# The end of an attention stage: the last query unit weighed in one part, tile 70 turned ahead, and a reordered batch norm

## The chip, the cores and the metric

The kernel runs on one Trainium2 chip, on all eight cores, one launch. No data passes between cores: core c makes one half (24 rows) of image c // 2, and repeats what it needs of the other images for the statistics of the batch norm. The time is that of the slowest core, in microseconds (us) on the device. Times of the kernel before: 347.01 us, median of three runs (346.69 to 347.68). Differences under about 0.3% of it can't be told from no change.

## The reference, cut to what matters

```python
# first layer: non-local attention, then a batch norm over all four images, plus the input
g_x     = maxpool2x2(conv1x1(x, Wg, bg)).reshape(B, Ci, -1)       # B, Ci, H, W = 4, 64, 48, 48
phi_x   = maxpool2x2(conv1x1(x, Wp, bp)).reshape(B, Ci, -1)       # 576 keys
theta_x = conv1x1(x, Wt, bt).reshape(B, Ci, -1)                   # 2304 queries an image
a = softmax(einsum('bcn,bcm->bnm', theta_x, phi_x), axis=-1)
y = einsum('bnm,bcm->bcn', a, g_x).reshape(B, Ci, H, Wd)
x = batchnorm_train(conv1x1(y, Ww, bw), gamma, beta) + x          # mean, var over (0, 2, 3)
# second layer: deformable 3x3 convolution
om     = conv3x3(x, w_off, b_off)                                 # 18 offsets and 9 masks a pixel
mask   = sigmoid(om[:, 18:])
cols   = bilinear_gather(x, py, px) * mask                        # 9 taps, each from 4 neighbours
out    = relu(bn(einsum('bckhw,ock->bohw', cols, w) + b))
```

The batch norm needs the mean and variance of all queries of all images, so no row of the first layer's result exists before the last query has been attended. Everything of the second layer comes behind it.

## The kernel before, in words

**Attention.** The queries of the four images are cut into 24 units (`UNITS`) of 384, and each unit into three tiles of 128 (72 tiles, `TILES`). For a tile TensorE (PE) makes the scores (L493, `scores`), VectorE (DVE) their negated maximum (L1027, `row_max`), ScalarE (ACT) the exponentials (L798, `exp`) with their sum, DVE the reciprocal of the sum (L1035), GpSimd (POOL) the division (L1272, `normalize`). PE then turns the tile's five key blocks by transposes (L501, `turn`), in two parts of two and three blocks (`KEY_PARTS`), each part in a bank of the accumulators `ps`. ACT copies a part, rounded, into `e_hi` (L810, `high_parts`), DVE puts the rest in `e_lo` (L1045, `low_parts`). For a whole unit PE then weighs (L566, `weigh`): 14 matmuls (`TERMS`), nine that read `e_hi` and five that read `e_lo`, all added up in one bank (`Y_BANK`; for the last unit a bank that scores have left). DVE takes the unit's statistics from that bank (L1054, `unit_stats`).

**Order on PE around the change.** It is written out by hand in the loop over `n` at the end of the attention: in step `n` the five transposes of tile `n` stand between a third of the matmuls of the unit before. A unit's first matmul waits for the statistics of the unit before (`stat_done`), since both use one bank, and in the last two steps no scores are left to fill that wait. The last unit (23, tiles 69 to 71) is weighed in two parts, columns 0 to 255 and then 256 to 383. `bank_left` makes a transpose wait until DVE has read what was in its bank (`low_done`).

**Batch norm.** Behind the last statistics DVE aggregates them (L1100), makes both variances (L1101 for the second layer, L1102 for the first), the shifted mean (L1104); ACT takes the roots (L858); DVE makes the reciprocal (L1106), two steps of a correction (L1108, L1109), the scale (L1110) and the shift (L1113). In this helper, `step`, each instruction waits for its own end before the next one is issued. Behind its root ACT loads the table of the sigmoid (`preload`, L740: the table load and one activation of one column).

**Second layer.** ACT scales rows in place, five pieces (L865, `affine`); DVE adds the input (L1125, `residual`), and the last piece is POOL's. PE fills its idle time by `stay_warm` (L610, five matmuls that give nothing), then turns the rows into a table of pixels in six groups (L627, `table_group`), with the convolution of the offsets (L650) between. ACT and DVE copy each group out of the accumulators (L872 and L1132, `copy_table`), SyncE (SP) stores it (L400). When all six have landed, POOL gathers the neighbours of each pixel and tap by 81 indirect transfers (L1321); DVE multiplies them by their weights (L1226) and adds corners (L1234, L1239), PE turns them (L677) and convolves (L686).

## Time and profile before

| | us |
|---|---|
| median of three runs | 347.01 |
| lowest, highest run | 346.69, 347.68 |
| profiled execution, its own time | 344.32 |
| its span on the slowest core (core 4) | 342.5 |
| spans of all eight cores | 338.8 to 342.5 |

The profiled execution took 2.7 us less than the median run, and its own time is 1.8 us above the span of its slowest core. The profile gives one core's span, from its first instruction to its last; a start is in us from the first, and a row of a timeline gives start, duration, engine, line, operation, tiles and count, with the engine's idle time before it in brackets and what ended it. The duration of a merged row runs from the start of its first instruction to the end of its last; matmuls overlap, so the step from one to the next is shorter than one lasts.

### The profile page before, as it was taken

The numbers are of one execution on the slowest core, as the hardware profiler recorded it, in microseconds if no ns is written. First come the engines' busy times: TensorE is split into PE (matmuls) and PEld (weight loads), VectorE is DVE, ScalarE is ACT, GpSimd is POOL, SyncE is SP. The second block draws the span as 40 slices with busy tenths as digits, with TensorE's granted clock in tenths as the row PEclk, the third lists the DMA queues.
The fourth block names the chain that finished last, engine by engine and source line by source line (L and its number), as shares of the span: only waits on it lengthen the run. The fifth ranks groups of instructions, "written<-read, shape, count | busy, mean of one in ns | idle before, by whom it ended". The sixth has DMA issues, their size and how long they took to land.

```text
span 342.5 us, 4935 instructions; the slowest of 8 cores (338.8 to 342.5 us)
## 1 busy us (share of the span) xinstructions
PE 261.4 (76%) x1521; PEld 213.5 (62%) x1521; DVE 271.7 (79%) x580; ACT 189.6 (55%) x474; POOL 179.7 (52%) x184
## 2 busy tenths in 40 slices
PE   1899999999999999999999998934312652127556
PEld 0467988999888998889998866313101331114356
DVE  0579999899998999999999566867998556856864
ACT  1378799877897768878888472011122223322454
POOL 5246257432365332234344022877878787877870
PEclk9999999999999999999999999985555686557878
DMA  7446010000100001000000034567565656566571
GB/s 182 131 141 230 2 34 2 3 0 4 34 0 2 0 3 26 12 0 2 1 3 0 2 135 166 176 181 191 152 182 151 170 168 189 174 187 178 168 222 57
DMA packets 10113, 31.34 MB, mean 92 GB/s; under 512 B 1719, under 2 KB 2664, under 8 KB 10088
## 3 DMA queue, kind: packets, MB, share of 16 engines
q0 software_dynamic: 6480, 21.24, 21.4%
q1 hardware_dynamic: 3608, 9.80, 9.3%
q8 instruction: 12, 0.20, 0.2%
q14 instruction: 13, 0.11, 0.1%
HBM read 27.02 MB, written 3.13 MB: 88 GB/s over the span
## 4 chain that ended last, share of the span: by engine, by line
PE 44%; POOL 28%; issue 10%; DVE 9%; DMA 4%; ACT 4%; POOLq 0%; SPq 0%; DVEq 0%; ACTq 0%
POOL patch L1321 28%; PE ps L566 15%; PE ps L501 9%; PE ps L493 9%; DMA x_own<-in_x 2%; DVE e_lo L1045 2%; PE ps L432 2%; PE ps L627 2%; DVE nmax L1027 2%; PE ps L473 1%; PE ps L419 1%; PE ps L434 1%; PE ps L433 1%; DVE theta L975 1%; DMA patch<-patch_table,idx 1%
## 5 line engine op out<-in xcount | busy, mean ns | idle before, releaser
L1321 POOL DMA_INDIRECT patch<-patch_table,idx x81 | 97.4, 1202 | 33.6 <-issue 24.4
L1272 POOL TENSOR_SCALAR a_sb<-e_sb,rden 128x640 f32<-128x640 f32 x72 | 58.0, 806 | 90.6 <-DVE rden L1035 90.5
L810 ACT ACTIVATE e_hi<-ps 128x256 fp32r<-128x256 f32 (+1 forms) x144 | 60.2, 438 | 24.5 <-PE ps L501 21.4
L1045 DVE TENSOR_TENSOR e_lo<-ps,e_hi 128x256 fp32r<-128x256 f32 (+1 forms) x144 | 65.7, 482 | 6.6 <-ACT e_hi L810 4.8
L501 PE MATMUL ps<-w,a_sb 128*128 128x128 f32 x360 | 67.4, 274 | 0.5 <-DVE e_lo L1045 0.4
L677 PE MATMUL ps<-w,samp 128*128 128x128 f32 x81 | 22.1, 401 | 59.7 <-DVE samp L1239 59.6
L1226 DVE TENSOR_TENSOR patch<-patch,wts 128x512 f32<-128x512 f32 (+2 forms) x29 | 39.2, 1351 | 24.6 <-DMA patch<-patch_table,idx 24.6
L677 PEld LDWEIGHTS ps<-w,samp 128*128 128x128 f32 x81 | 13.8, 199 | 68.7 <-DVE samp L1239 68.0
L1027 DVE TENSOR_REDUCE nmax<-ps 128x1 f32<-128x576 f32 x72 | 53.9, 749 | 0.9 <-PE ps L493 0.4
L798 ACT ACTIVATE e_sb<-ps,nmax 128x576 f32<-128x576 f32 x72 | 53.2, 739 | 2.5 <-DVE nmax L1027 2.4
L493 PE MATMUL ps<-phi,theta 128*128 128x288 f32 x288 | 53.1, 306 | 0.3 <-DVE theta L975 0.2
L898 ACT ACTIVATE patch<-patch,wts 128x128 f32<-128x128 f32 x64 | 20.4, 390 | 59.0 <-DMA patch<-patch_table,idx 59.0
L501 PEld LDWEIGHTS ps<-w,a_sb 128*128 128x128 f32 x360 | 45.9, 140 | 5.9 <-issue 2.9
L566 PE MATMUL ps<-e_hi,gw_hi 128*128 128x384 f32 (+2 forms) x125 | 45.5, 367 | 1.2 <-DVE stats L1054 1.1
L493 PEld LDWEIGHTS ps<-phi,theta 128*128 128x128 f32 x288 | 43.0, 188 | 2.5 <-DVE theta L975 0.8
L566 PE MATMUL ps<-e_hi,gw_lo 128*128 128x384 f32 (+2 forms) x100 | 35.0, 353 | 0.0
L686 PE MATMUL ps<-cols,wd 128*128 128x128 f32 (+1 forms) x90 | 27.6, 456 | 6.5 <-ACT cols L909 6.5
L566 PE MATMUL ps<-e_lo,gw_hi 128*128 128x384 f32 (+2 forms) x125 | 31.2, 349 | 0.0
L1234 DVE TENSOR_TENSOR sides<-patch 128x1024 f32<-128x1024 f32 (+2 forms) x29 | 26.2, 903 | 4.8 <-ACT patch L898 1.5
L1278 POOL TENSOR_TENSOR x_lo<-x_rest,x_hi 128x384 fp32r<-128x384 f32 x18 | 18.1, 1005 | 16.7 <-ACT x_hi L780 16.4
L566 PEld LDWEIGHTS ps<-e_hi,gw_hi 128*128 128x128 f32 x125 | 23.5, 188 | 3.5 <-ACT e_hi L810 1.3
L686 PEld LDWEIGHTS ps<-cols,wd 128*128 128x128 f32 x90 | 17.6, 252 | 12.7 <-issue 6.7
(108 smaller groups left out, 374.5 us busy)
## 6 DMA issues: line engine op xcount, KB each, us to landing
x_rest<-in_x SPq DMA_DIRECT2D x6, 576.0 KB, 9.4
patch<-patch_table,idx POOLq DMA_INDIRECT x81, 3.8
patch_table<-stage SPq DMA_DIRECT2D x3, 384.0 KB, 2.5
patch_table<-stage SPq DMA_DIRECT2D x2, 512.0 KB, 2.7
phi<-phi SPq DMA_DIRECT2D x3, 288.0 KB, 3.0
x_own<-in_x SPq DMA_DIRECT2D x1, 576.0 KB, 9.0
wd<-in_w_conv SPq DMA_DIRECT2D x1, 576.0 KB, 9.0
x_own<-in_x SPq DMA_DIRECT2D x1, 384.0 KB, 7.3
```

The source lines that it names most:

```text
L493: return pe.matmul(ps[:, F_BANK[n % 2] + h, 0:MH], theta[:, u, c * CH:(c + 1) * CH], phi[:, u // UPI, part, h * MH:(h + 1) * MH], start=(p ...
L501: return pe.transpose(ps[:, turned_bank(n, part), col:col + CH], a_sb[:, n % 4, at:at + CH], ident)
L566: mm = pe.matmul(attended(u)[:, c0 * CH:c1 * CH], w[:, u // UPI, k, :], e[:, u % 2, k, c0 * CH:c1 * CH], start=(i == 0), stop=(i == len(TE ...
L677: tr = pe.transpose(ps[:, col_bank(n, i), (k - k0) * CH:(k - k0 + 1) * CH], samp[:, n % NCH, k, :], ident)
L686: mm = pe.matmul(ps[:, bank, span], wd[:, k, :], cols[:, u % 2, k, span], start=(k == 0), stop=(k == KK - 1))
L798: act.activation(e_sb[:, n % 4, :].rearrange("p (h m) -> p h m", h=2), ps[:, F_BANK[n % 2]:F_BANK[n % 2] + 2, 0:MH], ACT.Exp, bias=nmax[:, ...
L810: act.activation(e_hi[:, u % 2, k0:k1, span], ps[:, turned_bank(n, part), 0:(k1 - k0) * CH].rearrange("p (k n) -> p k n", n=CH), ACT.Copy) ...
L1027: dve.tensor_reduce(nmax[:, n % 4:n % 4 + 1], ps[:, F_BANK[n % 2]:F_BANK[n % 2] + 2, 0:MH], AX.XY, ALU.max, negate=True).then_inc(nmax_rea ...
L1045: dve.tensor_tensor(e_lo[:, u % 2, k0:k1, span], ps[:, turned_bank(n, part), 0:(k1 - k0) * CH].rearrange("p (k n) -> p k n", n=CH), e_hi[: ...
L1226: dve.tensor_tensor(products, products, wts[:, t0:t0 + 4 * taps].unsqueeze(2).to_broadcast([CH, 4 * taps, C]), ALU.mult)\
L1272: pool.tensor_scalar(a_sb[:, n % 4, :].rearrange("p (h m) -> p h m", h=2), with_twin(e_sb[:, n % 4, :]), rden[:, n % 4:n % 4 + 1], 0.0, AL ...
L1321: pool.indirect_dma_start(patch[:, n % NCH, k].rearrange("p j o -> p (j o)"), None, patches, bass.IndirectOffsetOnAxis(ap=idx[:, n * KK + ...
```

## The change

PE: the loop over `n` ends two steps earlier. Behind it stand the five transposes of tile 70, five matmuls of unit 22 (the first third), the five transposes of tile 71, the other nine of unit 22, and the 14 of unit 23 at full width. Three of the four parts of these two tiles go to banks that the scores have left, so these transposes wait for exponentials that are over, not for DVE.

DVE: the second layer's variance is made ahead of the wait for the last statistics. One correction step is folded into a product `half_rs` = -0.5 * rs * gamma, so that scale = (nw2 - 3) * half_rs; the step before it is issued without a wait for its end.

ACT: the sigmoid's table is loaded behind the five `affine` pieces and three table copies, not ahead of them.

```diff
+        FREE = (F_BANK[(TILES - 2) % 2] + 1, F_BANK[(TILES - 1) % 2], F_BANK[(TILES - 1) % 2] + 1)
+        LATE_BANKS = {(TILES - 2, 1): FREE[0], (TILES - 1, 0): FREE[1], (TILES - 1, 1): FREE[2]}
+
         def turned_bank(n, part):
+            if (n, part) in LATE_BANKS:
+                return LATE_BANKS[n, part]
...
             def bank_left(n, part):
+                if (n, part) in LATE_BANKS:
+                    pe.wait_ge(exp_done, n + 1)
+                    return
...
-            for n in range(TILES):
+            for n in range(TILES - 2):
...
-            weigh(UNITS - 2, (NCH - 1) * third, len(TERMS))
-
-            weigh(UNITS - 1, 0, len(TERMS), 0, NCH - 1)
-            weigh(UNITS - 1, 0, len(TERMS), NCH - 1)
+
+            for k in range(MK):
+                turn_key_block(TILES - 2, k)
+            weigh(UNITS - 2, 0, third)
+            for k in range(MK):
+                turn_key_block(TILES - 1, k)
+            weigh(UNITS - 2, third, len(TERMS))
+            weigh(UNITS - 1, 0, len(TERMS))
...
             act.activation(sd2[:, :], var2[:, :], ACT.Sqrt).then_inc(sd_ready, 1)
-            preload(ACT.Sigmoid, 2)
             act.wait_ge(bn_step, BN0_STEPS)
...
                 affine(g)
                 if g >= 2:
                     copy_table(g - 2)
+            preload(ACT.Sigmoid, 2)
             for g in range(NGRP - 3, NGRP):
                 copy_table(g)
...
             unit_stats(UNITS - 2)
+            step(dve.tensor_scalar(var2[:, 1:2], pcol(P_RVAR), EPS, None, ALU.add), wait=False)
             unit_stats(UNITS - 1)
...
             step(dve.bn_aggr(mv[:, :], stats[:, :, :]))
-            step(dve.tensor_scalar(var2[:, 1:2], pcol(P_RVAR), EPS, None, ALU.add))
             step(dve.tensor_scalar(var2[:, 0:1], mv[:, 1:2], EPS, None, ALU.add))
...
-            step(dve.scalar_tensor_tensor(nw2[:, 0:1], rs2[:, 0:1], rs2[:, 0:1], var2[:, 0:1], ALU.mult, ALU.mult))
-            step(dve.tensor_scalar(nw2[:, 0:1], nw2[:, 0:1], -0.5, 1.5, ALU.mult, ALU.add))
-            dve.scalar_tensor_tensor(bn0[:, 0:1], rs2[:, 0:1], nw2[:, 0:1], pcol(P_GAMMA0), ALU.mult, ALU.mult)\
-                .then_inc(bn_scale, 1)
+            step(dve.scalar_tensor_tensor(nw2[:, 0:1], rs2[:, 0:1], rs2[:, 0:1], var2[:, 0:1], ALU.mult, ALU.mult), wait=False)
+            step(dve.scalar_tensor_tensor(half_rs[:, :], rs2[:, 0:1], -0.5, pcol(P_GAMMA0), ALU.mult, ALU.mult))
+            dve.scalar_tensor_tensor(bn0[:, 0:1], nw2[:, 0:1], -3.0, half_rs[:, :], ALU.add, ALU.mult).then_inc(bn_scale, 1)
             dve.wait_ge(bn_scale, 1)
```

Where the order moves. First PE, from the last matmuls of unit 21 on, before the change (L566 is `weigh`, L501 a transpose; `e_hi` and `gw_hi` belong to unit 22 from the third row on):

```order
L566 MATMUL ps<-e_lo,gw_hi 128x384 x4
L501 MATMUL ps<-w,a_sb 128x128 x5
L566 MATMUL ps<-e_hi,gw_hi 128x384
L566 MATMUL ps<-e_hi,gw_lo 128x384
L566 MATMUL ps<-e_hi,gw_hi 128x384
L501 MATMUL ps<-w,a_sb 128x128
L566 MATMUL ps<-e_hi,gw_lo 128x384
L501 MATMUL ps<-w,a_sb 128x128
```

and the same place in the change, where L575 is `weigh` and L507 a transpose:

```order
L575 MATMUL ps<-e_lo,gw_hi 128x384 x4
L507 MATMUL ps<-w,a_sb 128x128 x10
L575 MATMUL ps<-e_hi,gw_hi 128x384
L575 MATMUL ps<-e_hi,gw_lo 128x384
L575 MATMUL ps<-e_hi,gw_hi 128x384
L575 MATMUL ps<-e_hi,gw_lo 128x384
L575 MATMUL ps<-e_hi,gw_hi 128x384
L507 MATMUL ps<-w,a_sb 128x128 x5
```

The transposes of tile 70 now stand ahead of unit 22's first matmul, which is the one that waits for statistics, and those of tile 71 stand nine matmuls of unit 22 ahead of unit 23.

Then DVE from the last low parts on, before the change (`var` is the tile of the variances, `nw` that of the correction):

```order
L1045 TENSOR_TENSOR e_lo<-ps,e_hi 128x3x128
L1054 BN_STATS stats<-ps 128x6 x2
L1100 BN_AGGR mv<-stats 128x2
L1101 TENSOR_SCALAR var<-w 128x1
L1102 TENSOR_SCALAR var<-mv 128x1
L1104 TENSOR_SCALAR mean_b<-mv,w 128x1
L1106 RECIPROCAL rs<-sd 128x1
L1108 SCALAR_TENSOR_TENSOR nw<-rs,var 128x1
L1109 TENSOR_SCALAR nw<-nw 128x1
L1110 SCALAR_TENSOR_TENSOR bn<-rs,nw,w 128x1
L1113 SCALAR_TENSOR_TENSOR bn<-mean_b,bn,w 128x1
```

and in the change:

```order
L1067 BN_STATS stats<-ps 128x6
L1111 TENSOR_SCALAR var<-w 128x1
L1067 BN_STATS stats<-ps 128x6
L1114 BN_AGGR mv<-stats 128x2
L1115 TENSOR_SCALAR var<-mv 128x1
L1117 TENSOR_SCALAR mean_b<-mv,w 128x1
L1119 RECIPROCAL rs<-sd 128x1
L1121 SCALAR_TENSOR_TENSOR nw<-rs,var 128x1
L1122 SCALAR_TENSOR_TENSOR half_rs<-rs,w 128x1
L1123 SCALAR_TENSOR_TENSOR bn<-nw,half_rs 128x1
L1125 SCALAR_TENSOR_TENSOR bn<-mean_b,bn,w 128x1
```

The chain behind the aggregate has one instruction less, and `half_rs` doesn't read `nw`.

Last ACT from its root on, in the change (L753 is `preload`, L877 `affine`, L884 `copy_table`); before, the two rows of the sigmoid's load stood directly behind the root:

```order
L871 ACTIVATE sd<-var 128x2
L877 ACTIVATE xp<-xp,bn 128x7x48
L877 ACTIVATE xp<-xp,bn 128x8x48
L877 ACTIVATE xp<-xp,bn 128x10x48
L884 ACTIVATE stage<-ps 128x2x128
L877 ACTIVATE xp<-xp,bn 128x10x48
L884 ACTIVATE stage<-ps 128x3x128
L877 ACTIVATE xp<-xp,bn 128x8x48
L884 ACTIVATE stage<-ps 128x4x128
L753 ACT_TABLE_LOAD
L753 ACTIVATE unused<-w 128x1
L884 ACTIVATE stage<-ps 128x4x128
```

The load moved past five `affine` pieces and three table copies, and the fourth copy stands behind it.

## Rows read from the trace of the kernel before

**Rows 1.** The page: its first line, and the chain that ended last by engine.

```profile
span 342.5 us, 4935 instructions; the slowest of 8 cores (338.8 to 342.5 us)
...
PE 44%; POOL 28%; issue 10%; DVE 9%; DMA 4%; ACT 4%; POOLq 0%; SPq 0%; DVEq 0%; ACTq 0%
```

**Rows 2.** Stretches of core 4: busy us of PE, PEld, DVE, ACT, POOL; clock, DMA share, GB/s.

```profile
199.50:207.50 8.00, 7.97 (x62) 6.69 (x62) 5.02 (x10) 4.41 (x9) 2.14 (x2) 1.00 0.59 231
...
334.00:338.00 4.00, 4.00 (x25) 4.00 (x24) 3.37 (x6) 2.53 (x8) 0.00 (x0) 0.61 0.23 73
```

**Rows 3.** Timeline of PE, core 4, from 180 us to 207 us.

```profile
180.51 0.86 PE L566 MATMUL ps<-e_lo,gw_hi 128*128 128x384 f32 x4
...
186.39 0.71 PE L501 MATMUL ps<-w,a_sb 128*128 128x128 f32 x5
187.58 0.41 PE L566 MATMUL ps<-e_hi,gw_hi 128*128 128x384 f32 x1 [0.49 <-DVE stats L1054]
187.83 0.34 PE L566 MATMUL ps<-e_hi,gw_lo 128*128 128x384 f32 x1
...
191.21 0.28 PE L566 MATMUL ps<-e_hi,gw_hi 128*128 128x256 f32 x1
...
194.39 4.51 PE L610 MATMUL ps<-x_own,w 128*128 128x512 f32 x10
199.50 2.47 PE L627 MATMUL ps<-w,xp 128*128 128x128 f32 x18 [0.61 <-DVE xp L1125]
...
206.51 0.96 PE L627 MATMUL ps<-w,xp 128*128 128x128 f32 x6
```

**Rows 4.** Timeline of DVE, core 4, about the end of the attention.

```profile
185.93 1.04 DVE L1045 TENSOR_TENSOR e_lo<-ps,e_hi 128x256 fp32r<-128x256 f32 x2 [0.18 <-ACT e_hi L810]
186.88 0.55 DVE L1054 BATCH_NORM_STATS2 stats<-ps 128x6 f32<-128x384 f32 x1
...
194.59 0.57 DVE L1054 BATCH_NORM_STATS2 stats<-ps 128x6 f32<-128x384 f32 x1 [2.32 <-PE ps L566]
...
196.03 0.15 DVE L1101 TENSOR_SCALAR var<-w 128x1 f32<-128x1 f32 x1
196.22 0.15 DVE L1102 TENSOR_SCALAR var<-mv 128x1 f32<-128x1 f32 x1
...
196.91 0.22 DVE L1108 SCALAR_TENSOR_TENSOR nw<-rs,var 128x1 f32<-128x1 f32 x1
...
197.60 0.22 DVE L1113 SCALAR_TENSOR_TENSOR bn<-mean_b,bn,w 128x1 f32<-128x1 f32 x1
```

**Rows 5.** Timeline of DVE later on: two instructions of which the first isn't waited for.

```profile
210.92 0.18 DVE L1200 SCALAR_TENSOR_TENSOR in_lo<-flo,inside 128x18 f32<-128x18 f32 x1
211.02 0.17 DVE L1202 SCALAR_TENSOR_TENSOR in_hi<-flo,inside 128x18 f32<-128x18 f32 x1
```

**Rows 6.** Timeline of ACT, core 4, 190 us to 204 us.

```profile
190.27 0.94 ACT L810 ACTIVATE e_hi<-ps 128x256 fp32r<-128x256 f32 x2 [0.48 <-PE ps L501]
...
196.40 0.20 ACT L858 ACTIVATE sd<-var 128x2 f32<-128x2 f32 x1 [3.68 <-DVE var L1102]
196.62 1.28 ACT L740 ACT_TABLE_LOAD   x1
...
198.03 1.94 ACT L865 ACTIVATE xp<-xp,bn 128x336 f32<-128x336 f32 x3
...
203.70 0.60 ACT L872 ACTIVATE stage<-ps 128x512 f32<-128x512 f32 x1 [1.17 <-PE ps L627]
```

**Rows 7.** Timeline of POOL, core 4: the last division, and a gather that was held.

```profile
187.59 0.80 POOL L1272 TENSOR_SCALAR a_sb<-e_sb,rden 128x640 f32<-128x640 f32 x1 [0.95 <-DVE rden L1035]
...
242.31 2.62 POOL L1321 DMA_INDIRECT patch<-patch_table,idx  x1 [0.31 <-issue]
```

**Rows 8.** Timeline of DVE beside that gather, and the page's group of all gathers.

```profile
241.82 2.29 DVE L1226 TENSOR_TENSOR patch<-patch,wts 128x2048 f32<-128x2048 f32 x1
...
L1321 POOL DMA_INDIRECT patch<-patch_table,idx x81 | 97.4, 1202 | 33.6 <-issue 24.4
```

More of the change, by code:

```diff
@@ L135, in deformable_nonlocal @@
         nw2 = sb("nw2", [C, 2])
+        half_rs = sb("half_rs", [C, 1])
         bn0 = sb("bn0", [C, 2])
@@ L1083, in _, with step, pcol @@
                     unit_stats(u)
+            steps = [0]
+            def step(ins, wait=True):
+                steps[0] += 1
+                ins.then_inc(bn_step, 1)
+                if wait:
+                    dve.wait_ge(bn_step, steps[0])
+            def pcol(k):
+                return par[:, k:k + 1]
             low_parts(TILES - 1)
             unit_stats(UNITS - 2)
+            step(dve.tensor_scalar(var2[:, 1:2], pcol(P_RVAR), EPS, None, ALU.add), wait=False)
             unit_stats(UNITS - 1)
-            steps = [0]
-            def step(ins):
-                steps[0] += 1
-                ins.then_inc(bn_step, 1)
-                dve.wait_ge(bn_step, steps[0])
-            def pcol(k):
-                return par[:, k:k + 1]
             dve.wait_ge(stat_done, UNITS)
             step(dve.bn_aggr(mv[:, :], stats[:, :, :]))
-            step(dve.tensor_scalar(var2[:, 1:2], pcol(P_RVAR), EPS, None, ALU.add))
             step(dve.tensor_scalar(var2[:, 0:1], mv[:, 1:2], EPS, None, ALU.add))
```

## Prediction, made before the changed kernel was run

> **What bounds the kernel now.** I read the spans of the cores first, then the chain that ended last, then the busy time by stretch, then the timelines of the engines around the change. The chain [rows 1] has two long parts: PE until the attention ends, and POOL, whose 81 gathers lead to the end. Between them lies a passage in which one engine waits for the next, and the change works in that passage alone. In it the reader is to see five points. PE stands still for 0.49 us ahead of unit 22's first matmul, until the statistics are out of its bank [rows 3]. From there it works without a gap to 194.39 us, where `stay_warm` begins [rows 3]. The statistics of the last unit start at 194.59 [rows 4], and no row of the second layer can come before them. From then to PE's first table transpose at 199.50 [rows 3] all is a chain of small steps, and PE's padding ends 0.61 us before that. From 199.50 to 207.50 PE is the bound, 7.97 of 8.00 us busy at a granted clock of 1.00 [rows 2]; its last group is copied and stored, and the first gather follows. So whatever the passage gains up to 199.50 should move the gathers, and the end, by as much.
>
> **PE, one step at a time.** Four matmuls of full width last 0.86 us and one 0.34, so the step is (0.86 - 0.34) / 3 = 0.173 us. From 187.58 to 191.21 PE issued 14 of them and ten transposes: 3.63 - 14 x 0.173 = 1.21 us, 0.121 each [rows 3].
> Now the new order. Tile 70's transposes follow tile 69's, which start at 186.39 and need five steps, so PE could go on at 186.99. The first part goes to a bank that DVE has to leave: the low part that it waits for ends at 185.93 + 1.04 = 186.97. PE followed DVE's statistics (end 186.88 + 0.55 = 187.43) by 0.15 [rows 3, 4], so I let the transposes start at 187.12. They end five steps later, at 187.72. The statistics are out by then, and the gap is filled.
> Unit 22's 14 matmuls and tile 71's five transposes take 2.42 + 0.60 = 3.02 us, to 190.74. Unit 23 then needs 14 x 0.173 = 2.42 us, where its two parts took 194.39 - 191.21 = 3.18. It ends at 193.16, against 194.39: 1.23 us less. The last matmul is wider than before and ends a little later, by some 0.06 (0.34 against 0.28, the row of a narrower one); that leaves **1.17 us**.
> What must be ready: tile 71's division ends at 187.59 + 0.80 = 188.39, with 0.15 behind it 188.54, and PE asks for it at 187.72 + 5 x 0.173 = 188.59 [rows 7]. The margin is 0.05 us, and a miss costs its own size. ACT's copies of tile 71 take 0.94 us [rows 6] from about 189.0 and are through at about 190.0, ahead of 190.74. DVE's low parts (1.04) follow to about 190.5; they are asked for nine matmuls later, at 192.3.
> Both ends of this term: if the unit in one part alone gains, 3.18 - 2.42 - 0.06 = 0.70; if PE needs none of the 0.15 behind DVE, 1.30.
>
> **DVE.** The second variance leaves the chain: 196.22 - 196.03 = **0.19 us** [rows 4]. It now lies in the wait for the last statistics, which was 2.32 us long [rows 4] and still lasts over 1 us; were that wait gone, it would cost its 0.19 again. From the correction's first step to the shift lie 197.60 - 196.91 = 0.69 us [rows 4], three waited steps: two of three operands, and one with constants like the variance's, which takes 0.19. So a waited step of three operands takes (0.69 - 0.19) / 2 = 0.25. Now there are three of three operands, but the first isn't waited for. The nearest pair of that kind stands 0.10 apart [rows 5]. So 0.10 + 0.25 + 0.25 = 0.60 and a gain of **0.09**; with the first step at its full 0.25 it is a loss of 0.06. I take 0.09, since both instructions of the pair are of the same operation as here.
>
> **ACT.** The shift ends at 197.60 + 0.22 = 197.82 [rows 4], and the first `affine` starts at 198.03 [rows 6], held by the sigmoid's load. ACT's root began at 196.40, 0.03 us behind the variance's end at 196.22 + 0.15 [rows 4, 6], so the load holds the chain for 198.03 - 197.85 = **0.18 us**. The load itself began right behind the root, so with it left in place the second variance would still give its 0.19, and the 0.09 of the joined steps would be lost. The terms belong together: 0.46 with the load moved, 0.19 without, and that is the lower end.
> At its new place the load stands behind the third copy and ahead of the fourth, which waited 1.17 us for PE [rows 6]. Load and dummy held ACT 198.03 - 196.62 = 1.41 us, so the fourth copy starts some 0.24 later. PE asks for it ahead of its last group, at 206.51, and the copy ended at 203.70 + 0.60 = 204.30 [rows 3, 6]: 2.2 us of cover. If that were gone, the 0.24 would be paid. The store of that group waits for DVE's copy too, which comes later than ACT's.
>
> **The sum.** 1.17 + 0.19 + 0.09 + 0.18 = **1.63 us**. `stay_warm` takes 4.51 us from its start [rows 3] and would end at 193.16 + 4.51 = 197.67; the table's first rows are then due at 199.50 - 1.63 = 197.87, so the padding doesn't become the bound, by 0.2 us. The profiled execution took 344.32 us for its span of 342.5; it would take 342.69. The runs have a median of 347.01, 2.7 us more, and I take the same 1.63 from it: **345.4 us**, 0.47% less.
>
> **The rivals.**
> *A late tile 71.* PE's margin to the division is 0.05 us, and ACT and DVE hand each other the last parts with 0.7 us to spare. If one of these is late by 0.5 us, only 0.7 us of PE's term is left: 0.70 + 0.46 = 1.16 off, 345.9. For it speaks how tight the division is; against it, that a miss there costs only what it misses by. 0.10.
> *The sigmoid's load doesn't hold, or the chain doesn't shorten.* If `affine` can't start before 198.03 less PE's gain, for a reason that the profile doesn't show, 1.17 are left: 345.8. Against it: nothing but the load lies between 197.82 and 198.03. 0.06.
> *The gathers fall differently.* A gather lasted 2.62 us that began at 242.31, inside a DVE product that ran from 241.82 for 2.29 us, and it ended 0.82 us after that product [rows 7, 8]; the mean of 81 is 1.20. So a gather that starts inside a product is held until the product ends, and one such catch costs about 2.62 - 1.20 = 1.42 us. If two more gathers are caught on the slowest core, the end comes 2.84 - 1.63 = 1.21 us later than before: 348.2. It decides from two catches on; one leaves 346.8. Against it: both engines get their work from the same first gather, and the whole stage moves together, so the pattern should stay. Spans of 338.8 to 342.5 us on eight cores with one program [rows 1] show that such patterns do vary, to either side. 0.06 for slower, and as much for a like gain.
> The Trainium skill, SBUF — State Buffer, section Who interferes with whom, says that a pair of ports which DVE and GpSimd share is an exclusive lock, and that the one who issues first keeps it for the whole instruction. The held gather agrees with that in its start and end, 0.82 us behind the product. By that rule a catch would cost up to the whole product, 2.29 us here, and two of them on the slowest core would end at 345.4 + 4.6 = 350.0.
> *The clock near the end.* PE ran from 334 to 338 us, all 4.00 us busy, at a granted clock of 0.61 [rows 2], so it changed between 1.2 and 2.4 GHz there. If the change's shift moves that point, the last convolutions gain or lose some tenths; at full clock that stretch would have had 4.00 x 0.61 = 2.4 us of work. I give it no case of its own and widen the range by it, 0.5 us to each side.
>
> **How the numbers follow.** The forecast has 0.72, the late tile 0.10, the chain that doesn't shorten 0.06, gathers slower 0.06, gathers faster 0.06. The range starts from 345.4 with the ends of PE's term (0.70 to 1.30 in place of 1.17, so 345.3 to 345.9), takes in the second rival (345.8), and 0.5 us on each side for the end's clock, and as much again below for gathers that fall better: 344.3 to 346.4. About 0.3%, 1.04 us, is what a measurement can tell from no change, so faster means below 345.97. The forecast and the better gathers lie below it nearly always (0.72 and 0.06), the late tile and the unshortened chain about half (0.08 of 0.16); less some 0.09 of the forecast's weight for the runs' own scatter of 1 us: 0.77 faster. Slower takes 0.04 of the two extra catches' 0.06; the other 0.02, the 0.08 and the 0.09 make 0.19 for no change.
>
> **What would show it.** In the profile of the changed kernel: no idle time of PE ahead of unit 22, the stretch from there to `stay_warm` about 5.4 us (14 + 14 matmuls and five transposes), the last statistics about 1.2 us earlier than 194.59 against the same core's transposes of tile 69; from the last statistics' start to PE's first table transpose 4.45 us, not 4.91; the first `affine` 0.03 to 0.1 us behind the shift; the fourth copy right behind the load; and the gathers' group at about 97 us busy, as now [rows 8]. An idle PE ahead of tile 71, an `affine` that starts late, or gathers busy for more than 1 us longer would make the forecast wrong, each at its own step.

## The result, and the profile after

The changed kernel takes 345.54 us (median of 11 runs), the one before 347.68 us in the runs beside it (11): the ratio is 0.9937, with a 95% interval of 0.9911 to 0.9963. It is faster by 0.63%, between 0.4 and 0.9%. A run in which the cores of one die (0 to 3, or 4 to 7) fall behind the other's at a lower granted clock counts in no ratio and no interval here: that leaves out one of the eleven runs before, two of the eleven of the change, four of the seven of experiment 11, and all of experiments 9, 10 and 12, which therefore have no ratio. The one profiled execution doesn't show this: it took 345.26 us for a span of 343.4, against [rows 1]. So the passage is read in place, on every core, and not from the end of the span.

The page of the changed kernel: its first line, the chain by engine, and the group of all gathers (line, engine, operation, count | busy us, mean ns | idle before, releaser).

```profile
span 343.4 us, 4905 instructions; the slowest of 8 cores (337.6 to 343.4 us)
...
PE 45%; POOL 25%; issue 11%; DVE 8%; ACT 5%; DMA 4%; POOLq 1%; SPq 0%; DVEq 0%; ACTq 0%
...
L1333 POOL DMA_INDIRECT patch<-patch_table,idx x81 | 101.8, 1257 | 30.6 <-issue 21.6
```

The chain has its two long parts as before. The gathers of this core (1) are busy for 101.8 us, 4.4 more than those of the core in [rows 8]; on core 1 itself they were busy for 100.3 before.

Timeline of PE on core 1 of the changed kernel (start us, us, engine, line, operation, count, [idle before <-releaser]).

```profile
186.58 0.95 PE L575 MATMUL ps<-e_lo,gw_hi 128*128 128x384 f32 x4
187.37 1.45 PE L507 MATMUL ps<-w,a_sb 128*128 128x128 f32 x10
188.58 0.43 PE L575 MATMUL ps<-e_hi,gw_hi 128*128 128x384 f32 x1
...
189.54 0.71 PE L507 MATMUL ps<-w,a_sb 128*128 128x128 f32 x5
...
193.22 1.03 PE L575 MATMUL ps<-e_lo,gw_hi 128*128 128x384 f32 x5
194.09 4.45 PE L623 MATMUL ps<-x_own,w 128*128 128x512 f32 x10
198.68 2.47 PE L640 MATMUL ps<-w,xp 128*128 128x128 f32 x18
...
205.68 0.96 PE L640 MATMUL ps<-w,xp 128*128 128x128 f32 x6
```

Ten transposes stand in one row at 187.37 (tiles 69 and 70), unit 22 follows 1.21 us later with nothing in brackets, so the idle 0.49 of [rows 3] is gone; no bracket stands ahead of tile 71 (189.54) either. On none of the eight cores is PE idle for more than 0.02 us from tile 69 to the padding. From unit 22 to the padding PE works for 194.09 - 188.58 = 5.51 us.

Timeline of DVE on the same core, about the batch norm.

```profile
192.34 0.14 DVE L1111 TENSOR_SCALAR var<-w 128x1 f32<-128x1 f32 x1
194.28 0.56 DVE L1067 BATCH_NORM_STATS2 stats<-ps 128x6 f32<-128x384 f32 x1 [1.81 <-PE ps L575]
...
195.72 0.15 DVE L1115 TENSOR_SCALAR var<-mv 128x1 f32<-128x1 f32 x1
...
196.41 0.22 DVE L1121 SCALAR_TENSOR_TENSOR nw<-rs,var 128x1 f32<-128x1 f32 x1
196.55 0.15 DVE L1122 SCALAR_TENSOR_TENSOR half_rs<-rs,w 128x1 f32<-128x1 f32 x1
196.74 0.16 DVE L1123 SCALAR_TENSOR_TENSOR bn<-nw,half_rs 128x1 f32<-128x1 f32 x1
196.93 0.22 DVE L1125 SCALAR_TENSOR_TENSOR bn<-mean_b,bn,w 128x1 f32<-128x1 f32 x1
```

The second variance (192.34) lies in the wait for the last unit, which still lasts 1.81 us. From the correction's first step to the shift there are 196.93 - 196.41 = 0.52 us, 0.69 in [rows 4].

Timeline of ACT on the same core.

```profile
195.91 0.20 ACT L871 ACTIVATE sd<-var 128x2 f32<-128x2 f32 x1 [3.61 <-DVE var L1115]
197.19 1.95 ACT L877 ACTIVATE xp<-xp,bn 128x336 f32<-128x336 f32 x3 [1.07 <-DVE bn L1125]
...
201.72 1.28 ACT L753 ACT_TABLE_LOAD   x1
203.02 0.20 ACT L753 ACTIVATE unused<-w 128x1 f32<-128x1 f32 x1
203.13 0.58 ACT L884 ACTIVATE stage<-ps 128x512 f32<-128x512 f32 x1
```

The first `affine` now waits for the shift and starts 0.04 us behind its end (196.93 + 0.22). The load stands ahead of the fourth copy, which follows it at once and is done at 203.71, 1.97 us ahead of PE's last group (205.68).

Two stretches of this core that answer to those of [rows 2], with the same columns.

```profile
198.60:206.60 8.00, 7.92 (x62) 6.72 (x62) 5.10 (x10) 5.78 (x11) 2.14 (x2) 1.00 0.58 227
334.00:338.00 4.00, 3.70 (x25) 3.33 (x23) 2.82 (x6) 2.97 (x10) 0.00 (x0) 0.83 0.39 123
```

The table's stretch is as full and as fast as before (PE 7.92 of 8.00 us, clock 1.00); ACT's 5.78 holds the load.

The same four distances were read on all eight cores of every kernel: the start of tile 69's transposes, of the last unit's statistics, of the first table transposes, of the first gather. The table holds the medians over the cores in us; the cores of one kernel differ by up to 0.04 in the first two rows and by up to 0.25 in the third (0.4 and 1.2 in the columns of experiments 6 and 7).

| | before | changed | 1 PE only | 2 small steps only | 3 two parts | 5 behind root | 6 three loads | 7 no padding | 8 seven |
|---|---|---|---|---|---|---|---|---|---|
| tile 69 to statistics | 8.21 | 6.92 | 6.92 | 8.21 | 7.67 | 6.91 | 6.92 | 6.92 | 6.92 |
| statistics to table | 4.91 | 4.40 | 4.92 | 4.40 | 4.40 | 4.73 | 4.40 | 4.40 | 5.81 |
| table to first gather | 11.93 | 11.92 | 11.92 | 11.97 | 12.03 | 12.02 | 13.80 | 13.88 | 11.77 |
| tile 69 to first gather | 25.05 | 23.25 | 23.76 | 24.57 | 24.10 | 23.66 | 25.12 | 25.21 | 24.50 |

The first gather comes 25.05 - 23.25 = 1.80 us earlier against tile 69: 1.29 up to the statistics, from PE, and 0.52 from there to the table, from the small steps (the rows are rounded one by one). The measured medians differ by 2.1 us and the interval allows 1.3 to 3.1; so what follows the first gather took back some 0.5 us of the 1.80 at most.

Where it went in the profiled execution is seen on core 1, whose span grew from 341.4 to 343.4. Tile 69 came 2.16 us later (187.37 against 185.21: the core's start, which the change doesn't touch; over the eight cores of either run it lies between 184.0 and 187.4). The passage took 1.83 less, the gathers from first to last 123.38 in place of 121.86, 1.52 more, and the rest 0.15 more. The sum is 2.0. Over the cores, the gathers' stretch was 119.5 to 122.6 us before and 119.7 to 125.7 now.

### The profile page after: what moved, and what is told of

It is laid out like the page before. It is cut to its first block, busy times and chain, and to the rows that moved or that the text cites. A ratio compares the mean times of both kernels' runs of the same rounds, so it can differ in the third digit from the quotient of the medians.

```text
span 343.4 us, 4905 instructions; the slowest of 8 cores (337.6 to 343.4 us)
## 1 busy us (share of the span) xinstructions
PE 259.4 (76%) x1507; PEld 210.6 (61%) x1507; DVE 270.6 (79%) x580; ACT 188.4 (55%) x474; POOL 183.8 (54%) x184
## 4 chain that ended last, share of the span: by engine, by line
PE 45%; POOL 25%; issue 11%; DVE 8%; ACT 5%; DMA 4%; POOLq 1%; SPq 0%; DVEq 0%; ACTq 0%
POOL patch L1333 25%; PE ps L575 15%; PE ps L507 10%; PE ps L499 9%; DMA x_own<-in_x 2%; DVE e_lo L1058 2%; PE ps L425 2%; PE ps L438 2%; PE ps L640 2%; ACT patch L910 2%; DVE nmax L1040 1%; PE ps L479 1%; PE ps L440 1%; PE ps L439 1%; DVE theta L988 1%
## 5 line engine op out<-in xcount | busy, mean ns | idle before, releaser
L1333 POOL DMA_INDIRECT patch<-patch_table,idx x81 | 101.8, 1257 | 30.6 <-issue 21.6
L690 PE MATMUL ps<-w,samp 128*128 128x128 f32 x81 | 21.1, 385 | 62.6 <-DVE samp L1251 60.4
L507 PE MATMUL ps<-w,a_sb 128*128 128x128 f32 x360 | 66.8, 274 | 0.5 <-DVE e_lo L1058 0.4
L690 PEld LDWEIGHTS ps<-w,samp 128*128 128x128 f32 x81 | 13.0, 190 | 71.8 <-DVE samp L1251 68.1
L507 PEld LDWEIGHTS ps<-w,a_sb 128*128 128x128 f32 x360 | 45.7, 140 | 6.3 <-issue 3.2
L575 PE MATMUL ps<-e_hi,gw_hi 128*128 128x384 f32 x120 | 44.8, 373 | 0.7 <-DVE stats L1067 0.6
L575 PE MATMUL ps<-e_hi,gw_lo 128*128 128x384 f32 x96 | 34.3, 357 | 0.0
L699 PE MATMUL ps<-cols,wd 128*128 128x128 f32 (+1 forms) x90 | 26.8, 439 | 7.7 <-ACT cols L921 6.3
L575 PE MATMUL ps<-e_lo,gw_hi 128*128 128x384 f32 x120 | 30.5, 354 | 0.0
L1246 DVE TENSOR_TENSOR sides<-patch 128x1024 f32<-128x1024 f32 (+2 forms) x29 | 26.2, 903 | 5.1 <-ACT patch L910 1.3
L699 PEld LDWEIGHTS ps<-cols,wd 128*128 128x128 f32 x90 | 16.4, 235 | 14.2 <-issue 8.0
L575 PEld LDWEIGHTS ps<-e_hi,gw_hi 128*128 128x128 f32 x120 | 22.5, 188 | 2.8 <-issue 1.0
```

Of the source, the lines that this page charges most:

```text
L507: return pe.transpose(ps[:, turned_bank(n, part), col:col + CH], a_sb[:, n % 4, at:at + CH], ident)
L575: mm = pe.matmul(attended(u)[:, c0 * CH:c1 * CH], w[:, u // UPI, k, :], e[:, u % 2, k, c0 * CH:c1 * CH], start=(i == 0), stop=(i == len(TE ...
L690: tr = pe.transpose(ps[:, col_bank(n, i), (k - k0) * CH:(k - k0 + 1) * CH], samp[:, n % NCH, k, :], ident)
L699: mm = pe.matmul(ps[:, bank, span], wd[:, k, :], cols[:, u % 2, k, span], start=(k == 0), stop=(k == KK - 1))
L1333: pool.indirect_dma_start(patch[:, n % NCH, k].rearrange("p j o -> p (j o)"), None, patches, bass.IndirectOffsetOnAxis(ap=idx[:, n * KK + ...
```

## The experiments

Each has the changed kernel as its base, but the first, which has the kernel before. One profiled execution says nothing about a time to 1 us, for the reason above; so what counts in the first eight is the table, and in the last four the gathers' stretch (from the first one's start to the last one's end) and their busy time.

**1 and 2. Each half alone.** `pe_only` keeps the new order on PE, with the batch norm and the load as before; that is PE's part of the diff above, put into the kernel before. `small_steps_only` has the rest without PE's order; its edit of the changed kernel, cut:

```diff
-        FREE = (F_BANK[(TILES - 2) % 2] + 1, F_BANK[(TILES - 1) % 2], F_BANK[(TILES - 1) % 2] + 1)
-        LATE_BANKS = {(TILES - 2, 1): FREE[0], (TILES - 1, 0): FREE[1], (TILES - 1, 1): FREE[2]}
+        LATE_BANKS = {}
...
-            for n in range(TILES - 2):
+            for n in range(TILES):
...
-            weigh(UNITS - 1, 0, len(TERMS))
+            weigh(UNITS - 2, (NCH - 1) * third, len(TERMS))
+
+            weigh(UNITS - 1, 0, len(TERMS), 0, NCH - 1)
+            weigh(UNITS - 1, 0, len(TERMS), NCH - 1)
```

> The change's order on PE alone; DVE's small steps and the place of the sigmoid's table as before. Theory (the parts act one behind the other and add up): from the start of tile 69's transposes to the last statistics 6.91 us as in the changed kernel (8.21 before), from there to the first affine 3.44 as before (2.91 in the change), first table transpose to first gather 11.9; the first gather 1.3 us earlier than before, the time about 1.3 us or 0.4% below the kernel before. Rival (PE's gain is passed on only because the small steps behind it got shorter too; alone it is lost in a wait): 3.44 grows by up to 1.3 and the first gather stays.

> DVE's small steps and the later table load alone; PE's order and banks as before. Theory: 8.21 us to the last statistics as before, 2.91 from there to the first affine, so the first gather 0.53 us earlier than before and the time 0.5 us or 0.15% lower, which the runs can't tell from no change. Rival (padding on PE, 4.5 us, then ends later than the rows are ready): the first table transpose is held to 4.75 us behind the last statistics, and only 0.2 of the 0.53 arrives.

In place 1.29 us came from PE's order and 0.48 from the small steps; together 1.77, and both at once gave 1.80. So they add up. The times don't resolve the halves: ratios 0.998 (0.9945 to 1.0015) and 1.0023 (0.9982 to 1.0065), where 1.3 of 347 us is 0.37% and 0.5 is 0.14%.

**3. The last unit in two parts again**, tile 70 still ahead.

```diff
-            weigh(UNITS - 1, 0, len(TERMS))
+            weigh(UNITS - 1, 0, len(TERMS), 0, NCH - 1)
+            weigh(UNITS - 1, 0, len(TERMS), NCH - 1)
```

> The changed kernel with its last unit weighed in two parts again (columns 0 to 255, then 256 to 383). Theory (the 14 wide matmuls save 0.75 us of issue and give 0.06 back by a longer last one): from tile 69's transposes to the last statistics 6.91 + 0.70 = 7.6 us. Rival (the order of the transposes makes all of the gain, and the width nothing): 6.9 us.

7.67 against 6.92: the full width is worth 0.75 us, and by difference the new order of the transposes the other 0.54.

**4. The late tiles' banks in turn**, as `bank_left` would have it.

```diff
-        FREE = (F_BANK[(TILES - 2) % 2] + 1, F_BANK[(TILES - 1) % 2], F_BANK[(TILES - 1) % 2] + 1)
-        LATE_BANKS = {(TILES - 2, 1): FREE[0], (TILES - 1, 0): FREE[1], (TILES - 1, 1): FREE[2]}
+        LATE_BANKS = {}
```

> The changed kernel with the banks of tiles 70 and 71 as before, so their transposes wait for DVE's low parts. Theory (the banks that scores have left are what lets the transposes stand together): the second part of tile 70 waits for the low part of tile 69, which DVE ends about 1.5 us behind the start of tile 69's transposes; PE's first matmul of unit 22 starts about 0.8 us later than in the change, 7.7 us to the last statistics. Rival (DVE leaves the banks in time anyway): 6.9 us.

Timeline of PE, core 0 of this kernel.

```profile
186.63 1.13 PE L506 MATMUL ps<-w,a_sb 128*128 128x128 f32 x7
188.20 0.55 PE L506 MATMUL ps<-w,a_sb 128*128 128x128 f32 x3 [0.43 <-DVE e_lo L1057]
188.50 0.43 PE L574 MATMUL ps<-e_hi,gw_hi 128*128 128x384 f32 x1
```

The first seven transposes run through, then PE stands still for DVE's low part. The last statistics start at 194.21 on this core, 7.58 behind tile 69 in place of 6.92: 0.66 us, half of PE's term, hangs on banks that nobody has to leave. That is no third share beside the 0.75 and 0.54: it is more than the 0.54, so without the free banks the new order would lose all that it gains.

**5. The load back behind the root.**

```diff
             act.activation(sd2[:, :], var2[:, :], ACT.Sqrt).then_inc(sd_ready, 1)
+            preload(ACT.Sigmoid, 2)
             act.wait_ge(bn_step, BN0_STEPS)
...
-            preload(ACT.Sigmoid, 2)
             for g in range(NGRP - 3, NGRP):
```

> The changed kernel with the sigmoid's table loaded behind the root again, ahead of the affine pieces. Theory (the load starts right behind the root, holds ACT for 1.41 us and then holds the first affine, not DVE): last statistics to first affine 1.63 + 0.20 + 0.02 + 1.41 = 3.26 us, not 2.91; the first gather 0.35 us later. Rival (the shift from DVE is what the affine waits for, the load lies beside it): 2.9 us.

4.73 in place of 4.40: moving the load is worth 0.33, since the chain got shorter than the load by what the joined steps gained. The forecast's order (0.19 without the load moved, all of it with it) holds: 4.914 - 4.729 = 0.19.

**6. Two further loads behind the moved one**, to use up its cover.

```diff
-        unused = sb("unused", [C, 3])
+        unused = sb("unused", [C, 5])
...
             preload(ACT.Sigmoid, 2)
+            preload(ACT.Exp, 3)
+            preload(ACT.Sigmoid, 4)
```

> The changed kernel with three table loads in the place of one (sigmoid, exponential, sigmoid, each with its activation of one column), ahead of the fourth table copy. Theory (the load is hidden up to a cover of 2.0 us, the time from the end of the fourth copy, 203.71, to PE's last group, 205.68): 2 x 1.41 = 2.82 us more, so the copy ends 0.85 us too late; PE's last group and the first gather come about 0.9 us later, first table transpose to first gather 12.8 us, not 11.9. Rival (ACT's copies have no cover, each load counts in full): 14.7. Other rival (the copy is not waited for there at all): 11.9.

Core 0 of this kernel: timeline of ACT, then of PE, then two pieces of its chain of waits.

```profile
199.15 1.28 ACT L753 ACT_TABLE_LOAD   x1
...
202.15 1.28 ACT L753 ACT_TABLE_LOAD   x1
...
203.55 0.96 ACT L884 ACTIVATE stage<-ps 128x512 f32<-128x512 f32 x2
```

```profile
204.28 0.93 PE L640 MATMUL ps<-w,xp 128*128 128x128 f32 x6 [1.11 <-ACT stage L884]
```

```profile
205.25 0.57 DVE stage L1146
...
205.88 3.32 DMA patch_table<-stage
```

A load with its activation of one column takes 1.50 here, so 3.0 came on top of a cover of 1.97, and PE waited 1.11 of it. That step was as expected. But the table took 13.80, 1.88 more than in the changed kernel. The last store lasted 3.32 us, against 2.38 on this core of the changed kernel: the last three stores were issued within 1.72 us (204.16 to 205.88), where the changed kernel has 3.18 between them (203.08 to 206.26), and from 206 to 208 us the DMA share was 1.01, against 0.62. So the late copy on ACT cost twice here, first at PE and then on the queue of the stores. My expectation had only the first.

**7 and 8. The padding left out, or seven in place of five**, by the number in `stay_warm(5)`; without it the line is gone. It computes nothing that is used.

> The changed kernel without the five padding matmuls of PE behind the last unit. Theory A (the padding's only work is to keep the granted clock, and 4.6 us without it lower the clock): last statistics to first table transpose 4.4 us as now, but the granted clock falls to the lower level in the table's stretch, which is 8 us of PE at full clock, so first table transpose to first gather grows by 1 to 8 us. Theory B (the clock stays): 11.9 us as now, and the padding could go.

> The changed kernel with seven padding matmuls in place of five. Theory (with five, the padding ends 0.1 to 0.2 us before the rows are ready, so it is one step from being the bound): two more of 0.87 us each hold the first table transpose by 1.74 less that margin, last statistics to first table transpose 5.9 to 6.1 us, not 4.40. Rival (PE takes the transposes in between as soon as they are ready): 4.4.

Without padding the statistics-to-table distance stays at 4.40, so the padding isn't the bound. With seven it is 5.81: the row of seven lasts 6.17 us on core 1 and that of five 4.45, so 1.72 were added, of which 1.41 show, and the margin was 0.31 and not 0.2. But without it the table's stretch costs 1.4 to 2.6 us more (13.3 to 14.5 by core). Core 0 without padding: timeline of PE, then stretches (busy us of PE, PEld, DVE, ACT, POOL; granted clock, DMA share, GB/s).

```profile
192.38 1.03 PE L575 MATMUL ps<-e_lo,gw_hi 128*128 128x384 f32 x5
197.85 3.88 PE L639 MATMUL ps<-w,xp 128*128 128x128 f32 x18 [4.43 <-DVE xp L1136]
```

```profile
196.00:198.00 2.00, 0.15 (x1) 0.18 (x2) 1.16 (x6) 1.65 (x3) 0.00 (x0) 1.00 0.00 0
198.00:200.00 2.00, 2.00 (x11) 2.00 (x12) 1.75 (x4) 1.78 (x5) 1.41 (x2) 0.50 0.00 0
200.00:202.00 2.00, 2.00 (x12) 1.79 (x11) 1.98 (x4) 1.57 (x4) 0.30 (x1) 0.64 0.35 131
```

After 4.43 idle us PE ran at a granted clock of 0.50, which is 1.2 GHz, and its 18 transposes took 3.88 us in place of 2.47. The change's gain would be spent without the padding, which the change left as it was.

**9. DVE's products left out but for one element**, to price what holds the gathers; its output is not the layer's.

```diff
-                dve.tensor_tensor(products, products,
-                                  wts[:, t0:t0 + 4 * taps].unsqueeze(2).to_broadcast([CH, 4 * taps, C]), ALU.mult)\
-                    .then_inc(corner_step, 1)
+                dve.tensor_tensor(products[:, 0:1, 0:1], products[:, 0:1, 0:1],
+                                  wts[:, t0:t0 + 1].unsqueeze(2), ALU.mult).then_inc(corner_step, 1)
```

> The changed kernel without DVE's products of the gathered corners and their weights (one element of each is multiplied; ACT's share of the products, the adds and all that follows stay; the output is not the layer's). It measures what the products cost the gathers. Theory (a gather that starts inside a product is held to its end, and nothing else holds gathers): the gathers' group falls from 98 to 102 us busy to about 81 x 0.95 = 77 to 80, and from the first gather's start to the last one's end from 119.7 to 125.7 us on the eight cores to 100 to 104, with a spread under 2 us. Rival (the adds hold gathers as well; by the Trainium skill, SBUF — State Buffer, Who interferes with whom, a DVE instruction with two SBUF inputs contends with a GpSimd instruction that reads SBUF): still over 88 us busy, and a spread over 2 us.

On cores 4 to 7 the gathers' stretch fell to 104.1 to 106.1 us and their busy time to 79.9 to 82.7, a little more than expected (100 to 104 and 77 to 80), because one part of my theory was wrong: the adds hold gathers too. (On cores 0 to 3 they were 113.8 to 116.6 and 83.7 to 86.2.) Core 4 of this kernel, timeline of DVE and then of POOL.

```profile
216.80 1.22 DVE L1245 TENSOR_TENSOR sides<-patch 128x1024 f32<-128x1024 f32 x1
```

```profile
217.71 1.13 POOL L1332 DMA_INDIRECT patch<-patch_table,idx  x1 [0.30 <-issue]
```

The gather ended at 218.84, 0.82 behind the add's end at 218.02; its neighbours took 0.95. With this I read all gathers of the changed kernel: of the 325 that began inside a product or the first add of its corners (`sides`) with over 0.16 us of it left, 319 ended 0.80 to 0.84 behind its end. The other six began within 0.04 us of the product's own start, slipped ahead and took 0.95. Gathers that began in no instruction of DVE took 0.95 (their median). By core the products' share of the held time is 18 to 23 us and the adds' 1.5 to 2.7. The kernel's time was 348.23 us (three runs) against 347.33: cores 4 to 7 were done after 322.7 to 324.9 us, and cores 0 to 3 after 339.1 to 345.3.

**10. ACT scales two of four taps** in place of one, so that DVE's products get shorter.

```diff
-            return 1 if n >= 2 and k1 - k0 > 1 else 0
+            return (k1 - k0) // 2 if n >= 2 else 0
```

> The changed kernel with ACT multiplying half of each group's taps from the third chunk on (two of four, where it had one), so that DVE's products there are 1.2 us long in place of 1.75. Theory (shorter products hold fewer gathers, for less): 14 products shorter by 0.55 us, each of which holds at most one gather, so the gathers' group loses 4 to 7 us busy and the time falls by 3 to 7 us, to 339 to 343 (ratio to the kernel before 0.975 to 0.99). Rival (ACT, with 2.6 us more in each group, becomes the late one for the adds, and the buffers come free later): no gain, or slower.

A miss: 356.51 us (8 runs) against 347.33. Cores 4 to 7 came out at 328.1 to 333.2 us, with the gathers' busy time 4.5 to 11.9 us a core below the changed kernel's, 8.4 on average, where I expected 4 to 7. But cores 0 and 2 took 344 and 342, and cores 1 and 3 took 354.6; on core 1 ACT stood still for 23 us. With the products left out (9) it had been the same two groups of cores.

**11 and 12. The same products, cut by taps**, in halves (11) or one tap at a time (12), with ACT's work unchanged. The edit of 11; 12 has `cut = 4`.

```diff
-                dve.tensor_tensor(products, products,
-                                  wts[:, t0:t0 + 4 * taps].unsqueeze(2).to_broadcast([CH, 4 * taps, C]), ALU.mult)\
-                    .then_inc(corner_step, 1)
+                cut = 4 * -(-taps // 2)
+                for s0 in range(0, 4 * taps, cut):
+                    s1 = min(s0 + cut, 4 * taps)
+                    a = dve.tensor_tensor(products[:, s0:s1], products[:, s0:s1],
+                                          wts[:, t0 + s0:t0 + s1].unsqueeze(2).to_broadcast([CH, s1 - s0, C]), ALU.mult)
+                a.then_inc(corner_step, 1)
```

> Each product of DVE is cut into two instructions by taps, nothing else: the same products, 128x1024 at most in place of 128x2048. In the kernel before and the changed one a gather that starts inside a product ends 0.82 us after it: some 25 of 81 gathers per core, and 18.4 to 22.7 us of a core's 97 to 102 us of gathers; 81 unheld ones take 77. Theory A, a gather that waits gets in where one DVE instruction ends: what is left of a product when a gather starts falls to about half, so the gathers' busy time falls by about 10 us to 88 to 91 and their stage from 120 to 126 us to 110 to 115, with up to 3 us more of DVE (0.15 for each further instruction). Theory B, DVE's next instruction gets in first and the gather waits for both: busy 98 to 102 and the stage 120 to 127, as in the changed kernel. Theory C, on cores 0 to 3 ACT stands still as it did with the products left out and with two taps on ACT: their spans come out over 10 us longer than those of cores 4 to 7, though ACT has no more work than before. Time: A without C 334 to 338 us, A with C 345 to 357, B 345 to 348.

> Each product of DVE is cut into one instruction for each tap, 128x512 and 0.68 us each, nothing else: 65 instructions in place of 29, some 5 us more of DVE. Theory A, a gather that waits gets in where one DVE instruction ends: at most 0.68 is left of a product when a gather starts, so the held time falls from 18 to 23 us to 5 to 8, the gathers' busy time to 83 to 87 us and their stage to 105 to 111. Theory B, the gather waits for the whole row of instructions: busy 98 to 105, stage 121 to 130. Theory C, on cores 0 to 3 ACT stands still as in the two runs before: spans over 10 us longer than those of cores 4 to 7. Time: A without C 329 to 335 us, A with C 345 to 357, B 346 to 352.

The hold went as theory A has it: held by products 7.5 to 10.6 us a core in halves, and 3.3 to 4.8 by taps on cores 4 to 7 (18 to 23 before). The adds took some of it over, 7 to 9 us in halves and 5 to 7 by taps; so the gathers' busy time on cores 4 to 7 came down to 92.7 to 95.8 and 85.8 to 88.0, not to 88 to 91 and 83 to 87. There the gathers' stretch was 115 to 120 us in halves, where I had 110 to 115, and 109.4 to 111.4 by taps, at the upper end of 105 to 111; the spans were 333.7 to 338.7 and 327.0 to 329.2. And theory C held in part. In halves, cores 0 to 3 took 336.6, 349.1, 343.6 and 347.6, so only cores 1 and 3 lie over 10 us above all of cores 4 to 7; by taps all four do, with 349.1 to 360.5. The kernels are slower: 352.65 us with a ratio of 1.0151 (1.0087 to 1.0214), and 362.82 us (8 runs) against 346.9, above every range that I had given.

Rows of PE and ACT in the kernel cut by taps, core 1 and then core 4.

```profile
222.82 0.25 PE L663 MATMUL ps<-halo,wo 128*27 128x48 f32 x2
217.69 0.57 ACT L891 ACTIVATE om_sb<-ps,w 27x384 f32<-27x384 f32 x1 [5.92 <-PE ps L663]
249.18 0.57 ACT L891 ACTIVATE om_sb<-ps,w 27x384 f32<-27x384 f32 x1 [30.92 <-remote]
```

```profile
221.92 0.25 PE L663 MATMUL ps<-halo,wo 128*27 128x48 f32 x2
216.38 0.57 ACT L891 ACTIVATE om_sb<-ps,w 27x384 f32<-27x384 f32 x1 [5.51 <-PE ps L663]
222.21 0.57 ACT L891 ACTIVATE om_sb<-ps,w 27x384 f32<-27x384 f32 x1 [5.25 <-PE ps L663]
```

The same two copies of the offsets stand 5.8 us apart on core 4 and 31.5 on core 1. The second waits for one thing, PE's signal that the last matmuls of the convolution are done. On core 4 these end at 222.17 and the signal stands in the trace at 222.18. On core 1 they end at 223.07, and the signal stands there at 249.16, 26.1 us later. Three further signals of PE on core 1, for matmuls that the trace ends between 223.66 and 228.95, come within 0.19 us of that one. So what ACT stood still for was PE's signal. The ends of matmuls are modelled, so the trace can't tell late work from a late signal; it does show that only gather packets moved on this core's DMA queues from 218 to 249 us, so no transfer of code that the trace holds ended the wait. What delayed PE's signals is open.

## Why the prediction came out as it did, point by point

**The end.** Forecast 345.4, measured 345.54; the gain in place is 1.80 us where the sum had 1.63. That the two medians lie so close is partly luck: the forecast took its 1.63 from 347.01, and in the runs beside the change the kernel before had 347.68. The difference of the medians is no proof of the sum either: runs scatter by more than that.

**PE, 1.17.** Measured 1.29, next to the upper end of 1.30 that I had named. The term was mis-sized in three places. The first is the 0.15 behind DVE, which I took from PE's start after the statistics [rows 3, 4]. On core 1 the low part that the sixth transpose waits for ended 0.57 us behind the start of tile 69's transposes:

```profile
186.89 1.05 DVE L1058 TENSOR_TENSOR e_lo<-ps,e_hi 128x256 fp32r<-128x256 f32 x2 [0.19 <-ACT e_hi L823]
```

The sixth transpose was due at 0.60, so the hand-over took no more than 0.04, and the ten took 1.21 us where the sum had 1.33. The second is the stretch from unit 22 to the padding: 5.51 us where the sum had 2.42 + 0.60 + 2.42 = 5.44. The third is the 0.06 for a wider last matmul, which didn't occur. The last row of the kernel before (core 4) is this:

```profile
193.83 0.72 PE L566 MATMUL ps<-e_lo,gw_hi 128*128 128x128 f32 x5
```

It ends at 194.55, 0.16 us behind the start of the padding; in the change the last row ends at 193.22 + 1.03 = 194.25, again 0.16 behind it. Experiment 3 agrees with that, 0.75 for the width where I had 0.70. Together +0.12, -0.07 and +0.06 make the difference of 0.12 to within 0.01. Tile 71 was in time, with no bracket ahead of it.

**Second variance, 0.19.** Measured alone in experiment 5: 0.19. Its cover, the wait for the last statistics, is 1.81 us long.

**Joined steps, 0.09.** Mis-sized: from first step to shift 0.52 in place of 0.69, a gain of 0.17. I had 0.10 + 0.25 + 0.25 from start to start; measured are 0.14 + 0.19 + 0.19. The pair cost a little more, but the two waited steps take 0.15 and 0.16 us each, not the 0.22 of three operands [rows 4]. That goes with their scalar, which is a constant, as in the variance's step.

**The load, 0.18.** Right as a step. First `affine` at 0.04 behind the shift, inside the 0.03 to 0.1 that I gave. From the statistics to the table 4.40, where I had 4.45. Of its cover 1.97 is left, the 2.2 less the 0.24 by which I had the fourth copy start later. What it costs when the cover is gone I had put at the excess alone; experiment 6 shows that the last store adds to it.

**The padding.** I had it end 0.2 ahead of the table; the margin is 0.31 by experiment 8, still no bound.

**The rivals.** *A late tile 71* and *the load doesn't hold* didn't occur. *The gathers fall differently* did: cores 0, 1 and 2 of the profiled execution had gathers 1.5 to 3.4 us longer, core 3 2.0 shorter. With one profile of each kernel this can't be told from scatter to either side, which the spans of [rows 1] had suggested, and it was enough to hide the whole gain in that one execution. What I had reckoned as a catch of 1.42 was sized by the one long gather in [rows 7], against a mean that holds had already raised; against an unheld 0.95 it was 1.67. And catches are no rare event: in the changed kernel 25 to 27 gathers of a core begin inside a product, and each is held for 0.7 to 0.9 us on average. They are part of every core's 97 to 102 us in either kernel. I said that gathers busy for more than 1 us longer would make the forecast wrong; on the slowest core they were 4.4 longer than in [rows 8], and the measured ratio didn't follow, so that sign was too sharp for one profile. The Trainium skill (SBUF — State Buffer, section Who interferes with whom) states a lock on a pair of ports that DVE and GpSimd share, which whoever issues first keeps for the whole instruction. The reading of experiment 9 agrees with it: DVE was first in 319 cases and the gather in six. *The clock near the end* moved too: from 334 to 338 us it was 0.83 on core 1 and 0.90 on core 4, where the kernel before had 0.66 and 0.61 [rows 2]; no run here prices that.

## What to carry to other kernels

A gain in a passage through which everything must go is worth measuring in place, between two marks on every core, when stages on both sides of it scatter by more than the gain. The load that was moved under another engine's wait was free as long as its cover lasted, and beyond that it cost at PE and again on the queue of the stores; so look for the cover's end and for the queue after it. Before shortening an instruction that holds another engine, ask what the next thing in line will be: here the adds took over part of the hold, and cores 0 to 3 waited for PE instead. And where a wait has no named releaser, find what the instruction waits for in the kernel, and when that signal came.

## What the runs showed of the hardware that was not expected

- A gather of 0.95 us that begins inside one of DVE's products or adds waits for that instruction's end and 0.82 us more, whichever of the two it is. Cutting the products releases it between the pieces: on cores 4 to 7 the gathers' busy time went from 98 to 100 us a core down to 86 to 88.
- PE's signals can come late, on the cores of one die. On cores 4 to 7 of the kernels before and after and of experiments 9 to 12, ACT's 34 copies of what PE has convolved (the offsets) or turned (the corners) start within 0.1 us of PE's recorded end or of ACT's own last instruction. On cores 0 to 3 single ones start up to 2.1 us late before and 2.9 after, and the latest on each core by 7.7 to 26.2 in experiments 9 and 12. In halves (11) the late starts of over 0.5 us add up to 2.5, 28.3, 29.9 and 25.8 us on cores 0 to 3, whose spans are 336.6, 349.1, 343.6 and 347.6; so they go with the long spans, which took from the attempts on the held gathers what cores 4 to 7 gained (at most 329.2 us there in experiment 12). What delays the signals is not shown. It isn't the faster gathers alone: in experiment 1, whose gathers weren't changed, core 3 had one 27.1 us late and a span of 358.4. Nor is it always the same cores: in experiments 5 to 8 only cores 4 to 7 have them, up to 3.8 us.
- A wait without a named releaser need not be one of these. On cores 0 to 3, 2 to 7 of PE's 351 signals are missing from each of the traces before, after and in experiment 12. The ACT copy that waits 5.50 us on core 0 of the changed kernel, with no releaser named, waits the same 5.50 on core 4, there for PE.
- After 4.43 us without a matmul PE came back at a granted clock of 0.50 (experiment 7, core 0); in the table's stretch behind 4.45 us of padding it was granted 1.00 (the changed kernel, core 1).
